# Kept keys in a perceiver block: two copies of the sums of squares in 64-column tiles, the loop's copy in 32-column tiles

### What is the reference?

```python
def rmsnorm(x, g, eps=EPS):
    var = jnp.mean(jnp.square(x), axis=-1, keepdims=True)
    return x * jax.lax.rsqrt(var + eps) * g
...
q = (hidden_states @ Wq).reshape(B, Sq, H, D)
k = (encoder_hidden_states @ Wk).reshape(B, Skv, H, D)
v = (encoder_hidden_states @ Wv).reshape(B, Skv, H, D)
q = rmsnorm(q, gq)
k = rmsnorm(k, gk)
scores = jnp.einsum('bqhd,bkhd->bhqk', q, k) * scale
attn = jax.nn.softmax(scores, axis=-1)
out = jnp.einsum('bhqk,bkhd->bqhd', attn, v)
```

### What does the change do?

Two new functions make the same sums with pieces of 64 tokens (SQ = 64) in place of 32 (Q4 = 32): half as many matmuls, on 64-column tiles. The first copy calls them for keys and queries, and `xa_pe_ss` gets a flag that is true in `pair(0)` alone. The loop's copy calls what it called. Waits and semaphores stay.

```diff
-        def xa_pe_ss(e, p):
+        def xa_pe_ss(e, p, coarse):
...
-            xa_pe_q_ss(e)
-            xa_pe_k_ss(e, p).then_inc(ss_ps, 1)
+            if coarse:
+                xa_pe_q_ss_coarse(e)
+                xa_pe_k_ss_coarse(e).then_inc(ss_ps, 1)
+            else:
+                xa_pe_q_ss(e)
+                xa_pe_k_ss(e, p).then_inc(ss_ps, 1)
+
+        def xa_pe_k_ss_coarse(e):
+            for k in range(2):
+                for t in range(KT):
+                    col = B + k * KT + t
+                    for r in range(2):
+                        at = t % 2 * P + r * SQ
+                        m = e.matmul(ps[r * SQ:(r + 1) * SQ, SSB, col:col + Q4], ksq(t // 4 * 2 + k)[:, t % 4 // 2, at:at + SQ],
+                                     ones[:, 0:Q4], start=True, stop=True)
+            return m
+
+        def xa_pe_q_ss_coarse(e):
+            for b in range(B):
+                for r in range(2):
+                    m = e.matmul(ps[r * SQ:(r + 1) * SQ, SSB, b:b + Q4], sq[:, b, r, :], ones[:, 0:Q4], start=True, stop=True)
+            return m
...
-            xa_pe_k_ss(e, 0).then_inc(first_ss, 1)
+            xa_pe_k_ss_coarse(e).then_inc(first_ss, 1)
...
-            xa_pe_q_ss(e).then_inc(ss_ps, 1)
+            xa_pe_q_ss_coarse(e).then_inc(ss_ps, 1)
...
-                xa_pe_ss(e, i + 1)
+                xa_pe_ss(e, i + 1, y is None)
```

### Where does the old version spend its time?

The page is one execution under the profiler, slowest core; times in us unless marked ns, Lnnn a source line. Parts: engine busy times, 40 slices in busy tenths (PEclk is TensorE's granted clock), DMA queues, the critical chain, the costliest instruction groups (busy, mean ns, idle before and its releaser), DMA issues.

```text
span 982.6 us, 23948 instructions
## 1 busy us (share of the span) xinstructions
PE 940.2 (96%) x8420; PEld 791.4 (81%) x8421; DVE 649.4 (66%) x1010; ACT 567.4 (58%) x925; POOL 263.4 (27%) x167
## 2 busy tenths in 40 slices
PE   8779999999999999999999999999999999999996
PEld 7568788788888887788888887777888889878885
DVE  6256364654646575677777674756668888778876
ACT  4366365664655566555555643541377787778763
POOL 1111112121120141333333300010124454544541
PEclk9999999999999999999999999999999999999999
DMA  5616031230311432222222107210588999999995
GB/s 180 191 40 202 16 108 35 73 103 4 107 38 38 130 82 82 86 86 85 85 85 67 40 21 244 64 43 22 198 291 269 298 306 309 357 326 305 302 336 169
DMA packets 74885, 143.08 MB, mean 146 GB/s; under 512 B 13556, under 2 KB 40564, under 8 KB 74592
## 3 DMA queue, kind: packets, MB, share of 16 engines
q1 hardware_dynamic: 66992, 130.43, 39.5%
q0 software_dynamic: 7856, 12.16, 5.5%
HBM read 144.76 MB, written 15.07 MB: 163 GB/s over the span
## 4 chain that ended last, share of the span: by engine, by line
PE 74%; DMA 8%; SPq 5%; DVE 5%; issue 5%; ACT 2%; DVEq 0%; ACTq 0%; POOLq 0%
PE ps L319 18%; PE ps L321 17%; PE ps L320 17%; PE ps L782 6%; DMA w_raw<-in_w 4%; PE ps L758 3%; SPq L1035 2%; PE ps L735 2%; PE ps L1068 2%; PE ps L769 1%; PE ps L1080 1%; DMA w_and_lists<-in_w 1%; SPq L1276 1%; PE ps L867 1%; DMA x<-in_x_in 1%
## 5 line engine op out<-in xcount | busy, mean ns | idle before, releaser
L1093 DVE TENSOR_TENSOR w_l<-w_raw,w_h 128x1408 fp32r<-128x1408 f32 x76 | 121.8, 1624 | 31.3 <-ACT w_h L1089 21.9
L1089 ACT ACTIVATE w_h<-w_raw 128x1408 fp32r (+1 forms) x76 | 102.7, 1377 | 34.1 <-DMA w_raw<-in_w 31.6
L812 POOL TENSOR_TENSOR lw_l<-lw_raw,lw_h 128x1024 fp32r<-128x1024 f32 x32 | 77.3, 2428 | 132.2 <-ACT lw_h L808 127.3
L319 PE MATMUL ps<-w_h,xeT_h 128*128 128x352 f32 x288 | 97.3, 338 | 4.7 <-DVE w_l L1093 4.2
L320 PE MATMUL ps<-w_l,xeT_h 128*128 128x352 f32 x288 | 93.1, 323 | 0.0
L321 PE MATMUL ps<-w_h,xeT_l 128*128 128x352 f32 x288 | 93.0, 323 | 0.0
L1249 POOL DMA_INDIRECT xe<-xn_scratch,take x37 | 39.4, 1066 | 181.4 <-DVE give L1197 101.6
L1253 POOL DMA_INDIRECT y_scratch<-ob,give x34 | 82.3, 2421 | 21.3 <-issue 9.5
L319 PE MATMUL ps<-xT_hi,lw_h 128*128 128x512 f32 x192 | 77.4, 403 | 0.3
L321 PE MATMUL ps<-xT_hi,lw_l 128*128 128x512 f32 x192 | 76.0, 396 | 0.0
L320 PE MATMUL ps<-xT_lo,lw_h 128*128 128x512 f32 x192 | 75.8, 395 | 0.0
(11 more groups left out here) (319 smaller groups left out, 2506.5 us busy)
## 6 DMA issues: line engine op xcount, KB each, us to landing
w_raw<-in_w SPq DMA_DIRECT2D x78, 704.0 KB
w_and_lists<-in_w SPq DMA_DIRECT2D x39, 512.0 KB
w_and_lists<-in_w SPq DMA_DIRECT2D x39, 192.0 KB
rkB<-rk_scratch SPq DMA_DIRECT2D x56, 128.0 KB, 3.1
wq_raw<-in_Wq SPq DMA_DIRECT2D x8, 512.0 KB, 5.2
wo_raw<-in_Wo SPq DMA_DIRECT2D x16, 256.0 KB, 3.4
lw_raw<-in_kwT SPq DMA_DIRECT2D x8, 512.0 KB, 3.4
lw_raw<-in_qwT SPq DMA_DIRECT2D x8, 512.0 KB, 3.4
```

The lines of the kernel that those rows point to most:

```text
L319: nc.tensor.matmul(out_ap, lh, rh, start=first, stop=False)
L812: e.tensor_tensor(lw_l[n][:, :, :], lw_raw[n][:, :, :], lw_h[n][:, :, :], ALU.subtract).then_inc(lw_ready[n], 1)
L1089: e.activation(w13_h[:, k, n, :, :], w13_raw[:, slot(raw), n, :, :], ACT.Copy).then_inc(w13_hi_s, 1)
L1093: e.tensor_tensor(w13_l[:, k, n, :, :], w13_raw[:, slot(raw), n, :, :], w13_h[:, k, n, :, :], ALU.subtract).then_inc(w13_ready, 1)
```

### How fast was the old version?

| | us |
|---|---|
| median of 3 runs | 984.01 (978.87 to 985.05) |
| the profiled execution | 984.35 |
| its span | 982.6 |
| PE busy | 940.2 |
| DVE busy | 649.4 |
| ACT busy | 567.4 |
| POOL busy | 263.4 |

### What did the forecast say?

TensorE (PE), busy 940.2 of 982.6 us, bounds the kernel, with holes where it waits for fetched code. Terms -3.45 - 1.65 + 0.28 - 2.84 - 2.52 + 3.2 sum to -7.0: 984.0 to 977.0 us, range 975 to 979.

### What happened to the run time?

The kernel now needs 0.63% less time.

| | us |
|---|---|
| median before | 984.01 (978.87 to 985.05) |
| median after | 975.9 (975.58 to 979.6) |
| ratio | 0.9937, 95% interval 0.9907 to 0.9966 |
| span of the profiled execution before | 982.6 |
| span of the profiled execution after | 973.8 |

The changed kernel is 0.6% faster, 0.3 to 0.9 by the interval; the forecast was 977.0 us, 0.7% faster.

The account below looks back on a forecast made before the run.

Parts of the forecast that it names:

- First copy, keys: First keys' sums: 128 records at 30.6 ns, 3.92 us, no hole; q starts at 29.39 instead of 32.84, -3.45 us.
- The clock behind it: The 12 q records behind the first copy's keys run at full clock, 2.80 us instead of 4.45: -1.65 us.
- First copy, queries: First queries' sums: 32 wider records take 0.98 us against 0.70, +0.28 us.
- Second copy: Sums in the pair ahead of the loop: 4.90 us against 7.74, no hole, -2.84 us.
- the grid: PE's code arrives in pages of 128 records; boundaries move to 58, 186 and 314 of the first turn's group.
- The stretch behind it: From the second copy's end to the next scores: 8.33 us instead of 10.85, -2.52 us.
- The first turn: Loop's first turn, code unchanged: holes at 186 and 314, 18.59 us to the next scores against 15.39, +3.2 us.
- A: The loop's first turn gets no second hole: sum -10.2 us, 973.8 us; chance 0.15.
- B: 64-column records in the sums cost only double, 17.6 ns: -10.4 us, 973.6 us; chance 0.12.
- C: Clock does not come back behind the first and second copies: only -2.9 us, 981.1 us; chance 0.14.
- D: The loop no longer stays fetched, each later turn paying 7.4 us: +30 us, 1014 us; chance 0.04.
- E: The holes are no fetch of PE's code and stay: 988 us; chance 0.03.

Follow-up runs that it names:

- e6: Kernel before with the 2048 KB load of ctx issued behind the first rkB loads, PE's code the same; ratio to the kernel before 0.9948.
- e8: The changed kernel run again, nothing else altered; ratio to the kernel before 0.9913.
- e9: Changed kernel plus 32 small matmuls (64 records) ahead of the first queries' sums, spread over four column tiles; ratio to the kernel before 0.9924.
- e10: The changed kernel run once more, beside e9; ratio to the kernel before 0.992.
- e2: Changed kernel with the first copy back in 32-column sums, so 64-column tiles in the second copy alone; ratio to the kernel before 0.9978.
- e3: Changed kernel with 40 more small matmuls in the warm-up, moving later code by 80 records; ratio to the kernel before 0.9929.
- e4: Changed kernel with two large warm-up matmuls dropped and 66 small ones added, moving code by 128 records; ratio to the kernel before 0.9944.
- e7: Changed kernel plus 32 small matmuls (64 records) ahead of the first queries' sums, all on one column tile; ratio to the kernel before 0.9908.
- e5: Changed kernel with the loop's copy in 64-column tiles too; ratio to the kernel before 0.999.
- e1: Changed kernel with the second copy back in 32-column sums, so 64-column tiles in the first copy alone; ratio to the kernel before 0.9954.

### Why was the prediction right, point by point?

The time fell inside the range, 1.1 us from the number, and by the mechanism that was put down. Step by step, against the profile of the changed kernel:

1. *First copy, keys.* 25.53 to 29.39 is 3.86 us, 3.92 forecast, and q starts at 29.39, the number forecast. Right. e6 adds that 2.8 us of the hole that the change closed came from ctx's load beside it, and that those can be had without the tiles.
2. *The clock behind it.* The 12 q records took 2.90 us, 2.80 forecast. Right in this profile. As a rule it was too firm: e8 lost 1.45 us inside the group instead, at a granted clock of 0.69, e9 and e10 about as much, and e2's first copy shows 0.51 in 32-column sums. That e8 still came out as forecast is luck: its first turn took 17.29 us to the scores, 1.6 less than in the profile of after.
3. *First copy, queries.* 36.05 to 37.01, 0.96 us, 0.98 forecast.
4. *Second copy.* 4.79 us, 4.90 forecast, no hole, as the grid said.
5. *The stretch behind it.* 64.25 to 72.57, 8.32 us, 8.33 forecast.
6. *The first turn.* Holes after records 186 and 314, both as forecast, and 102.28 to 121.19 is 18.91 us, 18.6 forecast. It was called the weakest step; e3 and e4 show its mechanism. The price, taken over from the old second copy, is less sure: the first turn with two holes took 17.3 to 18.9 us in the six profiles that have them.

To turn 2 that makes 6.77 us, 7.0 forecast. It carried: the first transposes of the experts' items start at 700.6 us, at 707.0 before, 6.4 us earlier. The span fell by 8.8. The other 2.4 us came up in the experts' stage, whose code is the same. From the first to the last of those transposes it took 246.5 us before and 244.6 after, and 244.8 to 248.4 in the other ten, with 244.8 in e6, whose code there is that of before. So I take these 2.4 us for the luck of one profile and not for the change's. Nor does the 1.1 us between forecast and median say anything: the changed kernel's three medians lie 8.1, 8.3 and 7.0 us below those of the kernel before.

The cover for rkB was thinner than the prediction's 6 us. In the profile of after DVE waited 5.03 us for rkB and only 0.19 us for PE ahead of its last copy of the keys. Where rkB came 1.0 and 1.7 us later, in e3 and e9, PE stood idle 1.0 and 0.45 us longer.

The rivals. A (no second hole) was wrong for the change as it is, and is what e3, e7 and e9 turn it into. B (64-column records cost double) fell with rows 30 ns apart in both copies and with e5; its 17.6 ns was an assumption that no run shows. C (the clock does not come back) did not happen in the profile of after, where the granted clock was 1.00 in the stretches behind both copies; a milder form of it, 0.69 within the first copy, is in e8. D (the loop is fetched again in every turn) fell: the second turn has no hole, and in the profile of after no packet of that queue moves from 120 to 330 us. The stretch of the earlier trace rows covers five turns. But e3 has one packet in its second turn, around 152.5 us, without a hole; the prediction had named packets in later turns as a sign of being wrong, and why e3 has this one is open. E (the holes are not the fetch's) fell with e3, e4 and the dates of the packets.

What stays open is when the granted clock is lower behind a hole; no run shows what decides it. In the kernel before it was 1.00 through the first copy's hole of 4.88 us (27.7 to 32.6) and 0.62 behind it; in e6 it was 1.00 through that hole, 2.10 us there (27.11 to 29.21), and 0.61 behind it (29.47 to 33.90). In the first turn, from the group's end to the next scores:

| kernels | holes in the first turn | stretch behind, us | granted clock |
|---|---|---|---|
| before, e6 | one | 9.96 | 0.83 |
| e3, e7, e9 | one | 8.33, 8.33, 8.32 | 1.00 |
| after | two | 10.88 | 0.75 |
| e1, e2, e4 | two | 10.50, 9.96, 9.88 | 0.78, 0.83, 0.83 |
| e8, e10 | two | 9.59, 9.79 | 0.86, 0.84 |
| e5 | none | 8.33 | 1.00 |

So the 1.6 us that the prediction counts for the first turn's slow clock, 9.96 less 8.33, is one profile's value and not a constant.

### What carries over to other kernels?

Where PE stands still with "issue" in code that runs for the first time, and not in a later turn of the same code (2.38 us in the first turn of the kernel before, none in the second), count the records between two holes before looking for a semaphore. Here the count was 128, and two things closed holes: fewer instructions in the stretch (4.79 us instead of 7.74 in the second copy), and code moved so that the boundary fell elsewhere, as in e3 (one hole instead of two in the first turn). The holes stood in the fast records or just behind them (8.8 ns each in the earlier trace rows), and none stood in the 64-column sums, 30 ns each. The holes moved with the code as far as the loop's first turn, so price an edit at the later bursts of small instructions too: here one copy's gain of 5 us cost 3 us in a loop that nobody had touched. The wider tiles, slower on fetched code, did not pay in the loop: 4.78 instead of 2.82 us in each later turn of e5.

### What did the runs show that I had not expected?

A small record's cost depended on whether its neighbours went to other column tiles: at a granted clock of 1.00, 32 weight columns and 32 moving columns cost 8.8 ns a record over four tiles in the sums (12 ns in e9's padding), 33 ns with all on one tile in e7, and 64-column tiles, two in turn, 30 ns. For the small tile 33 over 8.8 is 3.8; no run here has all its records on one 64-column tile, so the like factor for the middle one is not measured. Where PE ran dry, 3.5 us (106.59 to 110.05) to 4.0 us (105.94 to 109.94 in e4) passed from the first instruction of one page to that of the next, and the hole beside the 2 MB load was more than twice as long, 4.88 us against 2.10 in e6, where the packet started at 26.9 instead of 30.2. And medians can hide 4 us that profiles show plainly at one place: e7 and e9 led by 4 us at turn 2, while single runs of one kernel lie further apart than that.
